# Smaller fills, two transfers for the maxima, paired exps in the last steps, and last outputs in two parts

## The diff under test

The fill tile is half as large, so `choice_rows` takes four transfers of 512 KB. The two fills of `slot_rows` are issued after the loads of units 1 and 2, the four of `choice_rows` one after each unit's load in the second batch, each with its own semaphore, which GpSimd awaits just ahead of the first scatter into either tensor. The maxima's two parts go out in one transfer each, the high part as soon as it is there. `LEAD` goes from 14 to 13. From key matmul `LAST_Q` (232 of 256) on, one exp covers two heads in neighbouring PSUM banks. ScalarE's half of the second norm's scaling moves from behind step (1, 3) to between the exps of step (2, 0); GpSimd computes the power ahead of the negated mean; in the steps of the last batch VectorE, not ScalarE, writes the h2T of the batch before. After the last values the output is evicted, transposed into two banks, and normalised by halves, without the 5 warming transposes ahead of it. The load of the expert slots gives each partition the two neighbouring rows of an expert.

```diff
     KS = MAX_ROW + 2
-    LEAD = PT + 6
+    LEAD = PT + 5
     PV_PIECES = 2
...
         sq_room = room(sq[:, :, :, :], "iws")
-        FILL = 4 * S
+        FILL = 2 * S
         NCLEAR = 2 * N * E // (P * FILL)
...
 
-                sp.wait_ge(mpart_ok, b * G + (g + 1))
-                for r in range(2):
-                    for part in range(2):
-                        row = r * HALF_ROWS + MAX_ROW + part
-                        sp.dma_start(q_op[row:row + 1, g, :, :].rearrange("o h s -> o (h s)"),
-                                     max_part[r * PT:(r + 1) * PT, i, part, :]).then_inc(s_mload[i], 16)
-
+                for part, done in enumerate((mpart_hi, mpart_ok)):
+                    sp.wait_ge(done, b * G + (g + 1))
+                    row = MAX_ROW + part
+                    sp.dma_start(q_op[row:row + HALF_ROWS + 1:HALF_ROWS, g, :, :].rearrange("o h s -> o (h s)"),
+                                 max_part[:, i, part, :]).then_inc(s_mload[i], 16)
+
+            assert NEMPTY == 2 and NCLEAR == G
+            empty_v = slot_rows.rearrange("(a p k) r -> a p k r", a=NEMPTY, p=P)
+            zero_v = choice_rows.rearrange("(a p r) e -> a p (r e)", p=P, r=FILL // E)
             for n in range(len(RUNS)):
...
                         load_max(b + 1, 0, 0)
-                    if (b, g) == (0, 1):
-
-                        sp.wait_ge(empty_ok, 2)
-                        er = slot_rows.rearrange("(a p k) r -> a p k r", a=NEMPTY, p=P)
-                        for a in range(NEMPTY):
-                            sp.dma_start(er[a], empty_rows[:, :, :]).then_inc(s_clear, 16)
-                        zr = choice_rows.rearrange("(a p r) e -> a p (r e)", p=P, r=FILL // E)
-                        for a in range(NCLEAR):
-                            sp.dma_start(zr[a], zeros).then_inc(s_clear, 16)
                     if b < B - 1:
...
                         load(b + 1, g)
+                        if b == 0 and g in (1, 2):
+                            sp.wait_ge(empty_ok, 2)
+                            sp.dma_start(empty_v[g - 1], empty_rows[:, :, :]).then_inc(s_clear, 16)
+                        elif b == 1:
+                            sp.dma_start(zero_v[g], zeros).then_inc(s_zero, 16)
                         if b == B - 2 and g > 0:
...
                 chunks = slice(i * EP * CC, (i + 1) * EP * CC)
-                sp.dma_start(xs[:, chunks, :], slot_rows.rearrange("(k p) r -> p k r", p=P)[:, chunks, :]
+                sp.dma_start(xs[:, chunks, :].rearrange("p (e c) r -> p e c r", c=CC),
+                             slot_rows.rearrange("(e p c) r -> p e c r", p=P, c=CC)[:, i * EP:(i + 1) * EP, :, :]
                              ).then_inc(s_xs[i], 16)
...
                     pool.wait_ge(xn2_act, b)
-                nc.gpsimd.tensor_scalar(minus_mean2[:, ts], mv2[:, ts, 0], -1.0, None, ALU.mult)
                 nc.gpsimd.tensor_tensor(rstd2[:, ts], var_eps2[:, ts], root[:, ts], ALU.pow).then_inc(rstd2_ok, 1)
+                nc.gpsimd.tensor_scalar(minus_mean2[:, ts], mv2[:, ts, 0], -1.0, None, ALU.mult).then_inc(mean2_ok, 1)
+                pool.wait_ge(mean2_ok, n + 1)
                 pool.wait_ge(rstd2_ok, n + 1)
...
                 pool.wait_ge(dest_ok, n + 1)
+                if b == 0:
+                    pool.wait_ge(s_clear, 16 * NEMPTY)
                 for k in range(2):
...
 
-            pool.wait_ge(s_clear, 16 * (NEMPTY + NCLEAR))
             def next_values(b, groups):
...
 
+            pool.wait_ge(s_zero, 16 * NCLEAR)
             for e in range(NE):
...
                 if u >= 2:
-                    act.wait_ge(s_mload[u % 2], 32 * (u - u % 2))
+                    act.wait_ge(s_mload[u % 2], 16 * (u - u % 2))
                 nc.scalar.activation(max_part[:, u % 2, 0, :], misc[0:HU * TB, 0:P], ACT.Copy).then_inc(mpart_hi, 1)
+
+            def exp_pair(u, t, i):
+
+                n, bank = (u * TB + t) * HU + i, key_bank((u * TB + t) * HU + i)[0]
+                first, second = KEY_ORDER[i], KEY_ORDER[i + 1]
+                act.wait_ge(key_mm, n + 2)
+                act.wait_ge(pv_mm, u * TB + (t - 1))
+                nc.scalar.activation(probs[:, t % 2, first:second + 1:second - first, :], ps[:, bank:bank + 2, :], ACT.Exp
+                                     ).then_inc(exp_ok, 2)
 
...
                             n = (u * TB + t) * HU + i
-                            act.wait_ge(key_mm, n + 1)
-                            if u * TB + t >= 2:
-                                act.wait_ge(pv_mm, u * TB + (t - 1))
-                            nc.scalar.activation(probs[:, t % 2, h, :], ps[:, key_bank(n)[0], :], ACT.Exp).then_inc(exp_ok, 1)
+                            if n >= LAST_Q:
+                                if i % 2 == 0:
+                                    exp_pair(u, t, i)
+                            else:
+                                act.wait_ge(key_mm, n + 1)
+                                if u * TB + t >= 2:
+                                    act.wait_ge(pv_mm, u * TB + (t - 1))
+                                nc.scalar.activation(probs[:, t % 2, h, :], ps[:, key_bank(n)[0], :], ACT.Exp
+                                                     ).then_inc(exp_ok, 1)
+                            if b > 0 and (g, t, i) == (2, 0, 1):
+                                scale_2(JOBS[b - 1])
                         if t == 0 and u > 0 and u % 2 == 0:
...
                             post_attnT(JOBS[b - 1])
-                        if b > 0 and (g, t) == (1, 3):
-                            scale_2(JOBS[b - 1])
-                        if b > 0 and (g, t) == (2, 0):
+                        if 0 < b < B - 1 and (g, t) == (2, 0):
                             post_h2T(JOBS[b - 1])
...
                             post_gap(JOBS[b - 1])
-            take_out(UNITS // 2 - 1)
+            act.wait_ge(out_t, UNITS // 2 - 1)
+            act.wait_ge(pv_mm, UNITS * TB)
+            for _, _, t0, t1, _ in LAST_JOBS:
+                nc.scalar.activation(oT[:, t0 * P:t1 * P], ps[:, PV_BANK, t0 * P:t1 * P], ACT.Copy).then_inc(ot_half, 1)
             for job in LAST_JOBS:
...
 
-            out_rows = misc.rearrange("p (t h i r) -> p t h i r", t=TB, h=HU, r=HALF)
+            def rows_of(bank):
+                return ps[:, bank, :].rearrange("p (t h i r) -> p t h i r", t=TB, h=HU, r=HALF)
+
+            out_rows = rows_of(MISC_BANK)
 
...
 
-            def normalise(j, t0=0, t1=TB):
-                g, b = 2 * j % G, 2 * j // G
+            def normalise(j, t0=0, t1=TB, g=None, rows=out_rows):
+                g, b = (2 * j % G if g is None else g), 2 * j // G
                 dve.wait_ge(attn_rec, j + 1)
...
                         attn[:, t0:t1, (g + i) * HU * D:(g + i + 1) * HU * D].rearrange("p t (h d) -> p t h d", d=D),
-                        out_rows[:, t0:t1, :, i, 0:D], den_rec[:, t0:t1, :, i, None].broadcast_to([P, t1 - t0, HU, D]), ALU.mult)
+                        rows[:, t0:t1, :, i, 0:D], den_rec[:, t0:t1, :, i, None].broadcast_to([P, t1 - t0, HU, D]), ALU.mult)
                 last.then_inc(attn_ok, 1)
...
                 last.then_inc(xn2_ok, 1)
+
+            def post_h2T(job):
+                b, n, t0, t1, _ = job
+                dve.wait_ge(h2_t, n + 1)
+                dve.wait_ge(logit_mm, b)
+                nc.vector.tensor_scalar(h2T[:, t0 * P:t1 * P], columns(job, P), mod_col[:, 3, b:b + 1], mod_col[:, 2, b:b + 1],
+                                        ALU.mult, ALU.add).then_inc(h2T_ok, 1)
 
...
                     scale_2(done)
+                elif now == (2, 1, 0) and b == B - 1:
+                    post_h2T(done)
                 elif now == (2, 3, 0):
...
                             beside(u, b, g, t, 2 * i + 1)
-            denominators(UNITS // 2 - 1)
-            for _, _, t0, t1, _ in LAST_JOBS:
-                normalise(UNITS // 2 - 1, t0, t1)
+            for i, (_, _, t0, t1, _) in enumerate(LAST_JOBS):
+                dve.wait_ge(out_half, i + 1)
+                nc.vector.reciprocal(den_rec[:, t0:t1, :, :], rows_of(LAST_OUT[i])[:, t0:t1, :, :, D]).then_inc(attn_rec, 1)
+                normalise(UNITS // 2 - 1 + i, t0, t1, G // 2, rows_of(LAST_OUT[i]))
             for job in LAST_JOBS:
...
                 if t == 0 and i == 0:
-                    pe.wait_ge(s_mload[u % 2], 64 * (u // 2 + 1))
+                    pe.wait_ge(s_mload[u % 2], 32 * (u // 2 + 1))
                 bank, back = key_bank(n)
...
                 values(UNITS - 1, G - 1, TB - 1, piece)
-            stay_warm(5, SPARE_BANK)
             pe.wait_ge(attn_ok, UNITS // 2 - 1)
-            outputs(UNITS // 2 - 1)
+            for i, (_, _, t0, t1, _) in enumerate(LAST_JOBS):
+                pe.wait_ge(ot_half, i + 1)
+                for t in range(t0, t1):
+                    last = nc.tensor.transpose(ps[:, LAST_OUT[i], t * P:(t + 1) * P], oT[:, t * P:(t + 1) * P], ident[:, :])
+                last.then_inc(out_half, 1)
```

(8 more changed lines are left out.)

## The computation

```python
h = _layernorm(x) * (1 + ca) + sa
qc, kc = q - q.mean(-1), k - k.mean(-1)          # 16 heads, D = 8
cov = einsum('bhsd,bhtd->bhst', qc, kc) / D
var_comp = q_var[..., :, None] * k_var[..., None, :] / D
attn = softmax(cov + var_comp)
x = x + ga * ((attn @ v) @ Wo)
h = _layernorm(x) * (1 + cb) + sb
# top 2 of 8 experts by h @ router_w.T + router_b, weights softmax of the two
y = (a * silu(b)) @ W_out[e]                      # a = h @ W[e], b = h @ V[e]
x = x + gb * (sum of the two experts' y, weighted)
```

## Where the time went without the edit

| what | value |
|---|---|
| median of three runs | 310.1 us |
| profiled execution | 307.44 us, of which the span is 305.7 us |
| PE busy (matmul) | 259.5 us, 85% |
| DVE busy (VectorE) | 225.3 us, 74% |
| ACT busy (ScalarE) | 184.0 us, 60% |
| POOL busy (GpSimd) | 129.4 us, 42% |
| row maxima, L884, x128 | 151.4 us, 1218 ns each |
| exp, L732, x256 | 138.6 us, 596 ns each |
| first exp to end of last | 47.0 to 230.9 us |
| fills of choice_rows, x2 of 1024 KB | 7.0 us from issue to landing |
| fills of slot_rows, x2 of 528 KB | 3.4 us from issue to landing |

### Profiler output for the unedited kernel

How to read it: one execution, slowest core, us unless ns; L and a number is a source line. 1 busy time by engine, 2 the same in 40 slices (tenths; PEclk the granted TensorE clock), 3 DMA queues, 4 the chain that set the end, 5 groups by cost and what they waited for, 6 DMA issues and landing times. The chain is left out here.

```text
span 305.7 us, 6149 instructions
## 1 busy us (share of the span) xinstructions
PE 259.5 (85%) x2162; PEld 120.5 (39%) x2162; DVE 225.3 (74%) x489; ACT 184.0 (60%) x357; POOL 129.4 (42%) x167
## 2 busy tenths in 40 slices
PE   7788679999799998999998998998998897999100
PEld 7343332322133322332332332332326797799100
DVE  4986799999599898999998999899232740354145
ACT  3544717899588789778778777878893220323000
POOL 6306889993007514027006007304037663076600
PEclk9999999999799999999999999999999989999855
DMA  7355107238623101516206054300000002311193
GB/s 210 96 152 171 61 1 233 62 158 312 185 80 99 58 27 34 149 40 214 69 1 194 27 176 141 100 0 3 2 8 21 1 16 56 90 45 41 48 297 115
DMA packets 27398, 29.00 MB, mean 95 GB/s; under 512 B 5415, under 2 KB 21222, under 8 KB 27112
## 3 DMA queue, kind: packets, MB, share of 16 engines
q1 hardware_dynamic: 23528, 24.59, 26.3%
q0 software_dynamic: 1536, 2.05, 2.2%
q10 hardware_dynamic: 2304, 1.97, 1.9%
HBM read 15.12 MB, written 14.52 MB: 97 GB/s over the span
## 5 line engine op out<-in xcount | busy, mean ns | idle before, releaser
L884 DVE TENSOR_REDUCE neg_max<-ps 128x2 f32<-128x1024 f32 x128 | 151.4, 1218 | 12.4 <-PE ps L1340 11.7
L732 ACT ACTIVATE probs<-ps 128x512 f32<-128x512 f32 x256 | 138.6, 596 | 32.2 <-PE ps L1355 30.1
L1355 PE MATMUL ps<-q_op,k_op 56*128 56x512 bf16 x256 | 85.9, 388 | 6.6 <-ACT probs L732 3.1
L1369 PE MATMUL ps<-probs,v_op 128*32 128x256 f32 x1024 | 82.2, 393 | 2.4 <-ACT probs L732 1.3
L1340 PE MATMUL ps<-k_op,q_op 54*128 54x512 bf16 x256 | 70.7, 386 | 3.7 <-DVE neg_max L884 2.2
L574 POOL DMA_INDIRECT slot_rows<-routed,dest x32 | 31.7, 991 | 55.3 <-DVE dest L1048 46.8
L1355 PEld LDWEIGHTS ps<-q_op,k_op 56*128 56x128 bf16 x256 | 20.8, 93 | 67.7 <-ACT probs L732 49.6
L1369 PEld LDWEIGHTS ps<-probs,v_op 128*32 128x32 f32 x1024 | 20.4, 108 | 40.3 <-issue 36.8
L1295 PE MATMUL ps<-ident 128*128 128x128 f32 x219 | 30.1, 295 | 3.8 <-POOL ident L444 1.6
L1295 PEld LDWEIGHTS ps<-ident 128*128 128x128 f32 x219 | 27.2, 154 | 5.6 <-issue 2.1
L603 POOL DMA_INDIRECT choice_rows<-qk_rest,back x16 | 15.5, 971 | 17.5 <-DVE slot_w L1188 12.6
(11 more groups left out here) (167 smaller groups left out, 295.9 us busy)
## 6 DMA issues: line engine op xcount, KB each, us to landing
q_op<-q_stack SPq DMA_DIRECT2D x32, 108.0 KB
k_op<-k_stack SPq DMA_DIRECT2D x32, 108.0 KB
choice_rows<-sq SPq DMA_DIRECT2D x2, 1024.0 KB, 7.0
q_stack<-qk_part SPq DMA_DIRECT2D x4, 384.0 KB, 2.7
k_stack<-qk_part SPq DMA_DIRECT2D x4, 384.0 KB, 2.6
slot_rows<-xn SPq DMA_DIRECT2D x2, 528.0 KB, 3.4
probs<-slot_rows SPq DMA_DIRECT2D x4, 264.0 KB, 4.0
x_sb<-in_L_attn_x SPq DMA_DIRECT2D x4, 256.0 KB, 4.3
```

Source lines behind the costliest of these rows:

```text
L732: nc.scalar.activation(probs[:, t % 2, h, :], ps[:, key_bank(n)[0], :], ACT.Exp).then_inc(exp_ok, 1)
L884: nc.vector.tensor_reduce(out=neg_max[:, n // PT % 2, n % PT:QT:PT], in_=ps[:, bank:bank + 2, :], axis=AX.X, op=ALU.max, negate=True).then ...
L1355: mm(ps[:, bank, :], k_op[rows, g, h, t * P:(t + 1) * P], q_op[rows, g, h, :], start=True, stop=True).then_inc(key_mm, 1)
L1369: last = mm(ps[32 * h:32 * h + 32, PV_BANK, cols], v_op[:, g, t, h, :], probs[:, t % 2, h, cols], start=(t == 0 and u % 2 == 0 and piece = ...
```

## Forecast, written ahead of the run

Attention was taken as paced by VectorE's row maxima, TensorE close behind. 3.2 + 1.1 + 0.8 + 0.7 + 0.4 - 1.5 = 4.7 us off 310.1 gave 305.4, taken as 304.9 us for a lower profiled execution; range 301 to 309.

## Measured

Change in run time: -2.8%.

The changed kernel takes 298.7 us (median of 10 runs, 297.86 to 302.06), the kernel before 307.43 us (10 runs). The ratio is 0.9721, with a 95% interval of 0.9683 to 0.9759: faster by 8.7 us. Executions more than 1.5% above the fastest of their kernel are left out of every ratio.

The account below looks back on a forecast made before the run.

Parts of the forecast that it names:

- the fills in small portions: First batch of attention: portions spread over six units should return 3.2 us, 2.6 of idle and 0.6 of slow clock.
- The wait for a unit's last maximum: At each unit's second step TensorE waits for a maximum just finishing: 15 units at 0.1 us, costing 1.5 us.
- One query less ahead of the keys: Start of attention: first key matmul and exp start earlier, half a step less remains behind the last maximum, saving 1.1 us.
- h2T on VectorE: End of attention, where ScalarE paces: the h2T activation of 0.78 us leaves it, counted as 0.8 us saved.
- paired exps: End of attention, where ScalarE paces: fused exps save perhaps 0.7 us over twelve pairs.
- Last outputs in two parts: After the last values: the last eviction of 0.60 us, split, overlaps its transposes, saving 0.4 us.

## Looking back

### Why the prediction was right on the direction and wrong on the size

The forecast was 304.9 us, from a sum of 4.7 us saved; measured were 298.7 us and 8.7 us saved. Two things make up the 6.2 us between forecast and time. The forecast started from a median of three runs, 310.1 us, where ten runs of the kernel before gave 307.43: a gain of 4.7 us from there is 302.7 us. The other 4.0 us are terms of the sum that were wrong. Faster by over 2%, which came, had been given a chance of 0.36, less than the 0.58 for within 2%. Places in attention are given below as (batch, unit, step), counted from 0, and the sizes come from two traces, one of each kernel, laid side by side.

**Main cause.** The largest part of the gain, 3.07 us, is a wait that was taken away in the first batch. There TensorE's second scores, those with keys on partitions (the keys), stood for 2.0 us and their weight load for 2.5 us until the small transfers of the row maxima had landed, and the granted clock then fell to 0.50. The three steps around the wait, (0,2,3) to (0,3,1), took 10.6 us before and 7.6 us in the changed kernel. The prediction put this part at 3.2 us, for the fills in small portions alone. The size was right, the reason half of it. With the four fills in one burst again the three steps stayed at 7.6 us and the kernel took 298.65 us, the same as the changed kernel. With four transfers of maxima again and small fills they stayed at 7.6 us too, and the kernel took 300.7 us (299.2 to 306.9). With both put back the first of them took 4.46 us instead of 2.45 and all three 9.6 us. The kernel then took 305.0 us. Of the 6.8 us that its traced execution took more than the changed kernel's, though, 4.4 us are a late start; another execution took 301.1 us. It takes the burst and the four issues together, and each of the two edits is a cure by itself. In the kernel before the last packets of the burst moved until 74.9 us and the loads behind them until 77.5 us, while the maxima, issued from 73.16 us, moved at 76.4 to 77.6 and were due at 76.8. That the size came out has some luck in it: the prediction had 2.6 us of idle and 0.6 us of slow clock, and the steps show 2.1 and 1.0.

**The wait for a unit's last maximum: the step that failed.** The prediction took off 1.5 us, 15 units at 0.1 us, for TensorE waiting at each unit's second step for a maximum that just finishes. It measures 0.3 us in all. With 14 maxima ahead instead of 13, two of these steps, (1,3,1) and (2,3,1), got 0.55 us shorter and the next ones as much longer. The others in the first three batches kept their length within 0.06 us, and 0.24 us came back in the last batch, where the maxima run out. So the wait is there in two units of 16, and TensorE catches up in the next step.

**ScalarE's scaling, not priced at all.** The move of its half of the second norm's scaling into step (2,0) of each batch was in the diff and got no term. With it put back alone, steps (2,0) and (2,1) took 1.8 us more over three batches, and the best executions were at 300.1 and 300.2 us. Its wait for GpSimd's shift stood in each batch ahead of exps whose scores were ready, 0.82 to 0.86 us each time. First before, then after, in batch 1:

```profile
114.17 0.88 ACT L695 ACTIVATE xn<-x_sb,shift,rstd 128x128 f32<-128x128 f32 x2 [0.84 <-POOL shift L542]
...
108.75 0.87 ACT L699 ACTIVATE xn<-x_sb,shift,rstd 128x128 f32<-128x128 f32 x2
```

**A second wait for the maxima, not priced either.** At the end of the third batch, in step (2,3,3), TensorE of the kernel before waited 0.68 us for the four small transfers, without any burst. This is gone and gives 0.37 us; with the four transfers put back alone it returned and cost 0.60 us.

**One query less ahead of the keys.** Forecast 1.1 us, measured 1.17 us at the start. With 14 again, 0.88 us is what it is worth at the end of attention; the difference is the 0.3 us above.

**h2T on VectorE, 0.8 us, and paired exps, 0.7 us.** These were mis-sized. In the last batch all steps from (3,1,3) to (3,2,1) give 0.79 us together, and the move of the scaling alone gives 0.50 of it by its own run. That leaves 0.29 us for h2T, with the cost of the shorter lead there already taken off; h2T was not put back by itself. The pairs give nothing: from key matmul 232 to the last one the lead grows from 8.45 to 8.50 us. A pair takes 1023 ns against twice 596, so ScalarE is quicker, but it isn't what those steps wait for. A likely reason, only argued, is that a pair can't start before its second scores are there; no run was made with the pairs alone. The page after has the pairs with their idle time, which TensorE's keys end:

```profile
L730 ACT ACTIVATE probs<-ps 128x1024 f32<-128x1024 f32 x12 | 11.7, 1023 | 1.9 <-PE ps L1389 1.3
```

**Last outputs in two parts.** Forecast 0.4 us, measured 0.20 us to the last h2T. No run was made for this, nor for the other load of the expert slots; all that lies behind the last h2T gives 0.4 us more.

**The start.** 1.89 us of the two traces' difference arises in the first 12 us of row maxima, on which no line of the diff acts. In the kernel before VectorE's shift of 4 elements a partition took 1.76 us, until GpSimd's subtraction ended; in the changed kernel it began 0.3 us ahead of that subtraction and took 0.22 us. It differs from one execution to another: among six traced executions of the changed kernel and its edits it was held in two. What share of the 8.7 us it has can't be told from these runs. With the shift moved ahead of the subtraction in the kernel before the maxima ran 2.28 us earlier, but the time was 307.3 us, the same as before: 1.30 us was lost again at the burst, and the rest ahead of the experts.

In sum, 4.7 us were forecast. Too little were 1.2 us for the feared wait, 1.7 us for the scaling, 0.4 us for the second wait for maxima and up to 1.9 us for the start; too much were 0.7 us for the pairs, 0.2 us for the outputs and some 0.3 to 0.5 us for h2T. That comes to 8.5 to 8.7 us at the last h2T, where the traces differ by 8.74.

### What to carry to other kernels

A small transfer on a deadline shares its queue with everything issued ahead of it, so count both the bytes queued there and the time that the issuing engine needs for each issue (0.5 to 0.7 us here); here a wait that needed two causes went when either was removed. Lay two traces side by side by the starts of one repeated instruction: equal steps drop out, and each gain has a place and a size, though two single traces also hold what chance put into them. Price every moved operation of a diff, above all one that stood in a queue ahead of work that was ready.

### What the runs showed of the hardware that was not expected

A VectorE operation of 4 elements a partition, with its inputs in SBUF, took 1.76 us beside a GpSimd subtraction of 2.12 us, and 0.15 to 0.64 us in the four traces of the changed kernel and its edits in which it began ahead of it. The row maxima, which read PSUM, kept their 1.22 us beside the same GpSimd work. First the kernel before, then the changed kernel, then the changed kernel with the burst of fills and the four transfers of maxima put back, where it took 1.88 us:

```profile
28.70 2.12 POOL L484 TENSOR_TENSOR qk_rest<-qk,qk_part 128x1024 f32<-128x1024 f32 x1
29.08 1.76 DVE L1123 SCALAR_TENSOR_TENSOR shift<-mv,rstd 128x4 f32<-128x4 f32 x1
...
28.73 0.22 DVE L1156 SCALAR_TENSOR_TENSOR shift<-mv,rstd 128x4 f32<-128x4 f32 x1
29.01 2.13 POOL L485 TENSOR_TENSOR qk_rest<-qk,qk_part 128x1024 f32<-128x1024 f32 x1
...
29.04 2.13 POOL L486 TENSOR_TENSOR qk_rest<-qk,qk_part 128x1024 f32<-128x1024 f32 x1
29.30 1.88 DVE L1157 SCALAR_TENSOR_TENSOR shift<-mv,rstd 128x4 f32<-128x4 f32 x1
```

In the last of these the two end together, at 31.17 and 31.18 us. The Trainium skill, SBUF — State Buffer, section Who interferes with whom, has the rule: a VectorE instruction with two SBUF inputs contends with a GpSimd instruction that reads SBUF. These traces agree.

In that last execution the start lost more. Its windows:

```profile
30.00:34.00 4.00, 1.76 (x10) 0.52 (x6) 4.00 (x4) 2.70 (x6) 3.86 (x3) 1.00 0.51 172
34.00:38.00 4.00, 3.36 (x7) 1.27 (x6) 1.71 (x2) 1.60 (x3) 3.77 (x5) 0.62 0.00 0
```

TensorE, busy 1.76 us of the first 4, was then granted 0.62 of the clock on average, so it ran at 1.2 GHz for most of the next 4 us. The second row maximum began 2.23 us later than in the changed kernel, the sixth 3.88 us later. With ScalarE's scaling put back the operation was held too, for 1.75 us: TensorE was busy 1.89 us of the same 4, the granted clock was 0.56 and 0.59 in the next two stretches of 4 us, and the first keys came 5.3 us late. In the kernel before the operation was held for 1.76 us and TensorE was busy 1.88 us, but the clock stayed at 1.00, and the lag stayed at 1.89 us. What decided between them isn't shown.
